# A graph layer's edge sort without its second array: paired destinations looked up by one-hot products, and eight instead of four message groups made within the sums

### What is the reference?

```python
key = (x[dst] @ Wk + bk).reshape(-1, H, DH)
msg = (x[src] @ Wm + bm).reshape(-1, H, DH)
query = (x[src] @ Wq + bq).reshape(-1, H, DH) / sqrt(DH)
scores = sum(query * key, axis=2)
alpha = softmax of scores over the edges of one source, times their count
out = segment_sum(msg * alpha, dst, N)
h = relu(batchnorm(out @ W1 + b1))
y = layernorm(x + (h @ W2 + b2))
```

### Which lines change?

The sort carries one array instead of two, and the two-array moves behind it carry two instead of three. The destinations of the paired edges are then no longer known from the sort: for each of 84 columns a product spreads the edge numbers over the partitions, VectorE compares them to make a one-hot matrix, products with the two halves of `dst` in bf16 pick the rows, and VectorE chooses the tile and sums. This is done two columns to a unit, in 42 units, seven ahead of each query block. All six query blocks now come first, then the twelve key blocks. 15 instead of 19 message groups come ahead of the pairs and eight instead of four within the sums; the third of the three later turns of the weights moves behind the second group of the sums.

```diff
-EARLY = 19
-PLACE = 17
-SHADE = 24
-EXTRA = {8: 24, 11: 25, 14: 26, 17: 27}
+UNITS = PT
+EARLY = 15
+PLACE = 13
+SHADE = 20
+EXTRA = {3: 20, 6: 21, 9: 22, 12: 23, 15: 24, 18: 25, 21: 26, 24: 27}
 BLANK = 6
-SOONER = 3
+REST = [(g, k) for g in range(SHADE, TILES // U) for k in range(U)]
+MID_SOFTMAX, BEHIND_WEIGHTS, AHEAD_OF_ENDS = 4, 10, 28
+QUERIES = 20
+LOOK = 26
...
+        look = span(big, LOOK)
+        at_row = look[0:2 * PT, 0:P // 2].bitcast(BF16)
+        hot = [look[:, P // 2 + i * P:P // 2 + (i + 1) * P].bitcast(BF16) for i in range(2)]
+        dst16 = [look[:, 320 + i * TILES // 2:320 + (i + 1) * TILES // 2].bitcast(BF16) for i in range(2)]
+        dst_part = look[:, 320 + TILES:320 + 2 * TILES].bitcast(I32)
+        looked = look[:, 320 + 2 * TILES:320 + 2 * TILES + 2 * PT]
+        query = [span(big, QUERIES + j) for j in range(PG)]
+        columns = [(a, j * U + k) for j in range(PG) for a in range(2) for k in range(U)]
...
+        told = [PS[2][:, a:a + 2 * P] for a in (0, 512)]
+        found = [PS[3][:, a:a + 2 * TILES] for a in (0, 512)]
...
+            return k < PG
+
+        def pair_ps(k):
+            p = 0 if is_query(k) else k % 2
+            return PS[2 * p], PS[2 * p + 1]
...
-            pool.wait_ge(tables, 1)
+            pool.wait_ge(queries_set, 1)
...
                 for k in range(BLOCKS):
                     if k >= 2:
                         pool.wait_ge(p_turned, k - 1)
-                    fetch(k % 2, pair_i[:, k % 3, :], (k // 3) * U, p_in[k % 2])
+                    n = k - PG
+                    if is_query(k):
+                        fetch(k % 2, pair_i[:, 0, :], k * U, p_in[k % 2])
+                    else:
+                        pool.wait_ge(keys_set, n + 1)
+                        fetch(k % 2, pair_i[:, 1 + n % 2, :], (n // 2) * U, p_in[k % 2])
                 step.skip(SORT)
 
             for g in range(EARLY, SHADE):
                 fetch_messages(g)
+
+            def fetch_rest(first, past):
+                for g, k in REST[first:past]:
+                    if k == 0:
+                        pool.wait_ge(m_turned, slot_before(g) + 1)
+                    fetch(slot_of(g), src_i, g * U, m_in[slot_of(g)], k, k + 1)
+            fetch_rest(0, MID_SOFTMAX)
...
-                pool.wait_ge(a_out, 16 * 2 * SENT)
                 step.skip(2 * SORT)
-            pool.sem_inc(a_all, 1)
-            late = pool.value_load(late_i[0:1, 0:1], min_val=0, max_val=ROWS + 2)
-
-            pool.wait_ge(m_turned, slot_before(SHADE) + 1)
-            fetch(slot_of(SHADE), src_i, SHADE * U, m_in[slot_of(SHADE)], 0, SOONER)
+
+            fetch_rest(MID_SOFTMAX, BEHIND_WEIGHTS)
             for n in range(1, 4):
                 pool.wait_ge(laid_added, n + 1)
                 split_weights(pool, step, whole, n)
                 pool.sem_inc(rest_split, 1)
 
-            for g in range(SHADE, GROUPS - 1):
-                fetch_messages(g, SOONER if g == SHADE else 0)
-            left = GROUPS - 1
-            pool.wait_ge(m_turned, slot_before(left) + 1)
+            late = pool.value_load(late_i[0:1, 0:1], min_val=0, max_val=ROWS + 2)
+            fetch_rest(BEHIND_WEIGHTS, AHEAD_OF_ENDS)
+            sent = AHEAD_OF_ENDS
...
-                k = g - BLANK
-                if k < U:
-                    pool.indirect_dma_start(out=rows[:, slot_of(left), k * D:(k + 1) * D], out_offset=None, in_=x[:, :],
-                                            in_offset=column(src_i, left * U + k)).then_inc(m_in[slot_of(left)], 16)
+                more = min(len(REST) - sent, 2 - g % 2)
+                fetch_rest(sent, sent + more)
+                sent += more
...
-            for n in range(4):
+            def keep_weights(n):
                 act.wait_ge(at_made, n + 1)
                 act.activation(alpha_t[0:96, n * GW:(n + 1) * GW], turned_weights[n], ACT.Identity)\
                    .then_inc(at_kept, 1)
+            for n in range(3):
+                keep_weights(n)
             for g in range(GROUPS - 2):
+                if g == 1:
+                    keep_weights(3)
...
-            (lo0, hi0), (lo1, hi1) = halves(va, 0), halves(va, 1)
+            lo0, hi0 = halves(va, 0)
             step(dve.tensor_copy(lo0, seqno))
-            step(dve.tensor_copy(lo1, key))
             dve.wait_ge(pay_made, 1)
-            high(pay, t1[:, 0:SORT], dd, [hi0, hi1])
+            high(pay, t1[:, 0:SORT], dd, [hi0])
             step(dve.tensor_copy(cols[:, :], col_i[:, :]))
-            v = sort(va, vb, 2, (same_before, same_behind, count_late, keep_late))
-            (lo0, hi0), (lo1, _) = halves(v, 0), halves(v, 1)
+            v = sort(va[:, 0:SORT], vb[:, 0:SORT], 1, (same_before, same_behind, count_late, keep_late))
+            lo0, hi0 = halves(v, 0)
...
-                step(dve.copy_predicated(moved[:, :, 0:n], going[:, s:WIDE].unsqueeze(1).to_broadcast([P, 3, n]),
+                step(dve.copy_predicated(moved[:, :, 0:n], going[:, s:WIDE].unsqueeze(1).to_broadcast([P, 2, n]),
...
+            dve.wait_ge(placed_pe, 3)
+            step(dve.tensor_copy(at_row, PS[1][0:2 * PT, 512:512 + P]))
             step.settle()
             dve.sem_inc(tables, 1)
+            step(dve.tensor_scalar(dst_part, dst_i[:, :], 255, None, ALU.bitwise_and))
+            step.settle()
+            step(dve.tensor_copy(dst16[1], dst_part))
+            step(dve.tensor_tensor(dst16[0], dst_i[:, :], dst_part, ALU.subtract))
+            step.settle()
+            dve.sem_inc(dst_split, 1)
...
+                def light(u):
+                    dve.wait_ge(unit_told, u + 1)
+                    if u >= 2:
+                        dve.wait_ge(unit_found, u - 1)
+                    dve.tensor_scalar(hot[u % 2], told[u % 2], signs[:, 5:6], None, ALU.is_equal).then_inc(hot_made, 1)
+
+                def choose(u):
+                    dve.wait_ge(unit_found, u + 1)
+                    for i in range(2):
+                        c = 2 * u + i
+                        a, t = columns[c]
+                        out = found[u % 2][:, i * TILES:(i + 1) * TILES]
+                        dve.scalar_tensor_tensor(out, cols[:, 0:TILES], place[:, 1, a, t:t + 1], out, ALU.is_equal,
+                                                 ALU.mult, accum_out=looked[:, c:c + 1]).then_inc(chosen, 1)
+
+                def set_keys(n):
+                    a, t = columns[n * U]
+                    dve.wait_ge(chosen, (n + 1) * U)
+                    dve.tensor_copy(pair_i[:, 1 + a, t:t + U], looked[:, n * U:(n + 1) * U]).then_inc(keys_set, 1)
+
+                light(0)
+                for u in range(UNITS):
+                    if u + 1 < UNITS:
+                        light(u + 1)
+                    for n in range(2 * PG):
+                        if 2 * u - 2 < (n + 1) * U <= 2 * u:
+                            set_keys(n)
+                    choose(u)
+                set_keys(2 * PG - 1)
...
-            for a in range(6):
+            for a in range(4):
...
+                def tell(u):
+                    if u >= 2:
+                        pe.wait_ge(hot_made, u - 1)
+                    for i in range(2):
+                        a, t = columns[2 * u + i]
+                        c = a * PT + t
+                        last = pe.matmul(told[u % 2][:, i * P:(i + 1) * P],
+                                         identb[0:2 * PT, c:c + 1].to_broadcast([2 * PT, P]), at_row,
+                                         start=True, stop=True)
+                    last.then_inc(unit_told, 1)
+
+                def find(u):
+                    pe.wait_ge(hot_made, u + 1)
+                    if u >= 2:
+                        pe.wait_ge(chosen, 2 * (u - 1))
+                    for i in range(2):
+                        for half in range(2):
+                            last = pe.matmul(found[u % 2][:, i * TILES:(i + 1) * TILES],
+                                             hot[u % 2][:, i * P:(i + 1) * P], dst16[half],
+                                             start=half == 0, stop=half == 1)
+                    last.then_inc(unit_found, 1)
...
+                tell(0)
+                tell(1)
                 for k in range(BLOCKS):
                     p = k % 2
+                    if is_query(k):
+                        for u in range(k * U, (k + 1) * U):
+                            find(u)
+                            if u + 2 < UNITS:
+                                tell(u + 2)
                     pe.wait_ge(p_in[p], 16 * U * (k // 2 + 1))
+                    if k <= PG:
+                        hold(pe, "pe", px_kept, k)
+                    elif k == PG + 1:
+                        pe.wait_ge(hot_made, UNITS)
+                        pe.wait_ge(chosen, 2 * UNITS)
                     if k >= 2:
                         pe.wait_ge(px_kept, k - 1)
-                    flip(PS[2 * p], rows[:, p, :]).then_inc(p_turned, 1)
-                    if k >= 1 and not is_query(k - 1):
```

(120 more changed lines are left out.)

7 lines of the change are left out of this document (2 added, 5 removed).

### Where does the old version spend its time?

One profiled execution on the slowest core, in us unless ns is written; L12 is line 12 of the kernel. 1 busy time (PEld: TensorE's weight loads), 2 busy tenths in 40 slices (PEclk: granted clock), 3 DMA queues, 4 the chain that ended last, 5 costly groups with the idle time before them and its releaser, 6 DMA issues. The chain is left out here.

```text
span 850.9 us, 8302 instructions
## 1 busy us (share of the span) xinstructions
PE 573.9 (67%) x2105; PEld 337.5 (40%) x2105; DVE 597.3 (70%) x1742; ACT 290.8 (34%) x532; POOL 605.2 (71%) x681
## 2 busy tenths in 40 slices
PE   1555555554667776576899467876878787787962
PEld 0222222232344553353444334443645455455631
DVE  5999999976100111037899589897399999999995
ACT  0112212111111111103200124676366767677554
POOL 7777777776677777677577677654677777777771
PEclk9975555556756556665899697999799998999996
DMA  2544435323111111224600255654379999999965
GB/s 60 165 137 164 153 136 178 134 93 131 41 53 54 53 53 51 45 96 140 263 2 2 45 150 144 180 174 154 122 273 399 368 376 374 374 377 377 380 238 183
DMA packets 47621, 146.61 MB, mean 172 GB/s; under 512 B 17007, under 2 KB 24892, under 8 KB 47564
## 3 DMA queue, kind: packets, MB, share of 16 engines
q1 hardware_dynamic: 22056, 67.97, 23.5%
q10 hardware_dynamic: 7748, 47.81, 14.2%
q0 software_dynamic: 17760, 30.20, 12.1%
HBM read 84.96 MB, written 64.14 MB: 175 GB/s over the span
## 5 line engine op out<-in xcount | busy, mean ns | idle before, releaser
L563 POOL DMA_INDIRECT rows<-in_x,src_i x189 | 190.8, 1010 | 61.9 <-issue 59.6
L674 POOL DMA_INDIRECT z_d<-big,out_i x182 | 178.4, 980 | 65.1 <-issue 54.7
L563 POOL DMA_INDIRECT rows<-in_x,pair_i x126 | 120.6, 957 | 47.7 <-issue 43.3
L1653 PE MATMUL ps<-ident,rows 128*128 128x128 f32 x322 | 68.5, 377 | 93.6 <-DMA rows<-in_x,src_i 51.2
L1653 PEld LDWEIGHTS ps<-ident,rows 128*128 128x128 f32 x322 | 53.8, 195 | 134.6 <-DMA rows<-in_x,src_i 69.5
L823 ACT ACTIVATE room<-room,lnsm 128x128 f32<-128x128 f32 x208 | 82.4, 481 | 2.2 <-DVE lnsm L1618 2.2
L1444 DVE SCALAR_TENSOR_TENSOR ringB<-ps,bkc,zring 128x896 f32<-128x896 f32 x12 | 13.8, 1151 | 80.5 <-PE ps L1649 80.5
L1648 PE MATMUL ps<-ringA,wm 128*128 128x512 f32 x56 | 53.3, 1052 | 23.7 <-ACT ringA L697 21.2
L1585 DVE BATCH_NORM_STATS2 lnst<-room 128x6 f32<-128x128 f32 x322 | 64.6, 278 | 0.8
L1610 DVE TENSOR_TENSOR room<-room,ps 128x512 f32<-128x512 f32 (+1 forms) x92 | 51.1, 612 | 16.7 <-PE ps L1933 16.7
L697 ACT ACTIVATE ringA<-ps 128x896 f32<-128x896 f32 x24 | 22.0, 917 | 117.5 <-PE ps L1653 117.5
(11 more groups left out here) (395 smaller groups left out, 1181.6 us busy)
## 6 DMA issues: line engine op xcount, KB each, us to landing
z_d<-zring ACTq DMA_DIRECT2D x24, 896.0 KB, 3.8
room<-in_x SPq DMA_DIRECT2D x22, 896.0 KB, 6.8
y<-room ACTq DMA_DIRECT2D x22, 896.0 KB, 5.8
rows<-z_d SPq DMA_DIRECT2D x14, 896.0 KB, 8.9
ringB<-z_d SPq DMA_DIRECT2D x7, 896.0 KB, 7.4
zring<-z_d SPq DMA_DIRECT2D x6, 896.0 KB, 12.5
room<-last_d SPq DMA_DIRECT2D x22, 224.0 KB, 3.5
zring<-in_x SPq DMA_DIRECT2D x5, 896.0 KB, 6.7
```

Source lines behind the costliest of these rows:

```text
L563: pool.indirect_dma_start(out=rows[:, slot, k * D:(k + 1) * D], out_offset=None, in_=x[:, :], in_offset=column(table, t + k)).then_inc(don ...
L674: pool.indirect_dma_start(out=z_d[:, :], out_offset=at, in_=group(big, g)[:, k * D:(k + 1) * D], in_offset=None, bounds_check=N - 1, oob_i ...
L1653: last = pe.transpose(out[:, k * P:(k + 1) * P], data[:, k * P:(k + 1) * P], ident[:, :])
```

### What were the times without the change?

| | |
|---|---|
| median of three runs | 853.17 us (849.44 to 857.1) |
| profiled execution | 852.71 us, span 850.9 us |
| busy: GpSimd, VectorE, TensorE, ScalarE | 605.2, 597.3, 573.9, 290.8 us |
| VectorE busy in 50 to 100, 200 to 250, 250 to 300 us | 47.77, 10.16, 4.94 us of 50 |
| TensorE busy in 250 to 300 us, granted clock there | 35.60 us of 50, 0.57 |
| GpSimd busy in 250 to 300 us | 37.81 us of 50 |

### Faster or slower?

The kernel now needs 2.3% less time.

The changed kernel takes 832.0 us (830.55 to 835.17, median of four) against 853.0 us before: ratio 0.977, 95% interval 0.974 to 0.980. Its profiled execution has a span of 830.9 us.

| stage, from the start of one event to that of the next | before, us | after, us | difference |
|---|---|---|---|
| start to first pair gather | 194.1 | 150.2 | -43.9 |
| to last pair gather | 164.7 | 177.6 | +12.9 |
| to first scatter of weights | 52.4 | 51.9 | -0.5 |
| to first product of GpSimd in the sums (group 6) | 102.6 | 102.8 | +0.2 |
| to its last product | 72.0 | 81.4 | +9.4 |

What follows compares the result with a forecast made beforehand. It took one chain to bound the kernel: GpSimd's gathers, softmax after the last pair block, weight scatter, sums. Pairs starting near 157 us, less lookups, left 13 to 15 us, sums roughly even: 839 us from 853.0, range 818 to 860.

Steps and rivals of the forecast that it cites:

- a shorter sort: VectorE, ahead of the pairs: one array sorted, 117 steps of two fewer save some 31 us, transposes, signs, copies, products 10 more.
- 28 fewer gathers: GpSimd's message stage ahead of the pairs: 28 gathers leave at 1.32 us each, 37 us saved.
- the lookups: 42 units between query blocks, from near 177 us; queries end near 248, keys near 347 us against 360.
- the start: First pair gather: near 157 us instead of 194.1, as the savings of sort and gathers fit each other.
- the extras: Message groups made within the sums: three groups with one take 10.8 us, 3.2 us each without; four more cost about 5 us.
- the weight turn: Ahead of the sums: three instead of four weight turns roughly repay the about 5 us of the four more extras.
- 13 to 15 us of gain: What is left at the end of the key gathers, near 347 us against 360, after the lookups' cost.
- VectorE's part: The sort ahead of the query columns: some 31 us from steps and an estimated 10 from transposes, signs, copies and products.
- A block with seven units: Pair stage, TensorE and VectorE: seven lookup units and a query block make 12 us against 9.2 us of gathering.
- A unit: One lookup unit: a 256-column comparison (0.43 us) and two of 196 (0.36 us each), about 1.2 us of VectorE.
- the block that interrupts the units: Each query block stops the lookup units while flip, copy and product run, some 5 us at that stage's half clock.
- The forecast's strongest way to be wrong: Lookup units at 2 us make a query block 18 us; keys end 25 us later than before, time near 875 us.

### Why was the prediction right?

The forecast was 839 us, from a shorter sort and 28 fewer gathers ahead of the pairs, less what the lookups cost, with the sums about even. The time was 832.0 us. The direction and the mechanism held; four terms were mis-sized, two that made the forecast too slow (the start, the lookups) and two that made it too fast (the extras, the weight turn). That the sum came within 7 us is in part luck: at the last pair gather 13 to 15 us of gain were forecast and 31 us were there, and behind it nothing was forecast to be lost and 11 us were.

- **Main cause.** The gain is the earlier start of the pair gathers, 150.2 instead of 194.1 us, which reaches the end nearly one for one less what is given back later. It takes both halves. With the 28 gathers put back and the short sort kept, the pairs started at 188.6 us and the kernel took 860.0 us, slower than the 853.0 before. With the second array put back into the sort and the gathers still moved, GpSimd waited 33.6 us for VectorE, the pairs started at 187.6 us, and the kernel took 877.1 us (one run). Before, VectorE wrote the query columns at 190.0 us and GpSimd was through with its queue at 191.8 us, so shortening either alone leaves the other in its place.
- **The start of the pairs, forecast near 157 us, was 150.2.** The 28 gathers themselves were worth the 37 us counted (28 x 1.33); but some 2.3 us in which GpSimd waited for a late signal of VectorE went too, as the changed kernel signals the query columns by themselves, and the 105 gathers that stayed were 1.29 instead of 1.33 us apart, another 4 us, whose cause is open. VectorE's part was forecast 41 us earlier and came 46.9 us earlier (the query columns are written at 143.2 instead of 190.0 us). A min or max fell from 426 to 298 ns, as counted; with the second array put back alone the columns came 42.5 us later, so the rest of the sort was counted too low.
- **The lookups beside the query blocks, the largest error.** From the first unit to the end of the queries 71 us were forecast (177 to 248 us), and it took 62.2 us (168.9 to 231.1 us). A block with seven units was priced at 12 us, with TensorE at the half clock it had in the pair blocks; it took 10.6 us on average and 10.1 us once settled. A unit took 1.07 instead of 1.2 us of VectorE, which is 5.5 us over the 42 units. The rest is the block that interrupts the units. Its flip, copy and product were put at some 5 us at the half clock, and only 3.6 us of them are in the 12 us (seven units at 1.2 us are 8.4). VectorE waited 4.98 us for the one such block that ran at a granted clock of 0.50, and 2.40 us for each of the other four. The small products raised the clock: it was 0.89 in the stretch of the lookups, with 314 matmuls in 62 us, and 0.67 in the same stretch with the lookups left out, with 100 matmuls. The Trainium skill, page "TensorE: Matmul & The Clock Gate", section "What's actually happening", says that the default state is throttled and that activity releases it; the trace agrees with these two numbers.
- **The lookups are not free, as forecast.** The pair stage, from the first pair gather to the last, grew from 164.7 to 177.6 us. With the lookups left out (keys gathered for the wrong nodes) it took 161.5 us and the kernel 819.0 us, so they cost 13 us.
- **The four more extras in the sums, forecast at 5 us, took 9.4 us** from GpSimd's first product (group 6) to its last, though only three of the four more lie in that stretch. A turn of three groups with an extra takes 10.76 us, as forecast from the trace before; but GpSimd's two products and three gathers for two groups take 7.4 us, 11.1 us for three groups, and bind as well. Without those gathers the stretch fell from 81.4 to 78.8 us only, against 72.0 us with four extras: the extras' chain accounts for some 6.8 us and the gathers for the remaining 2.6. The forecast priced every extra alike and put the last one's place at nothing: its message is made three groups ahead of its use, where it was ten, and the step to the last product took 6.7 instead of 3.1 us (5.4 us without the gathers). No run took the extras' work on TensorE and ScalarE away with the gathers kept, so the split is read from the one side.
- **The weight turn moved behind the first groups, forecast to give 5 us back, gave some 3 us, and the same stage lost them again.** From the first scatter of weights to GpSimd's first product in the sums it was 102.6 us before and 102.8 us after. Within it, VectorE's second and third weighing lie 4.15 instead of 7.22 us apart, which is the turn's gain. Against it, the extra behind group 3 makes one step 5.98 instead of 4.17 us, and the first weighing begins 73.5 instead of 71.8 us behind the first scatter (73.2 to 73.5 us in every run that has the change). There the scattered weights are read back while six gathers run, where before three waited until the scatters had landed; that the gathers delay the read-back is likely and not shown.
- **The forecast's strongest way to be wrong**, units of 2 us with both engines waiting for each other and 875 us in all, did not come: in a unit VectorE has no gap, and only TensorE waits, 0.44 us.
- From the last product of the sums to the end 267.1 us passed instead of 265.0. The four runs with an edit have 264.8 to 265.9 us there, so this is no more than executions differ by.

### What carries over to other kernels?

Where two engines arrive together at the point that starts the next stage, price a change by the later of the two after it: here 44 us came only because the sort (46.9 us) and the gather queue (41.6 us) were shortened by nearly the same amount. Work that is moved out of the way has to be priced in the place it goes to, on every engine that it takes with it: the groups cost their chain of turn, copy and product, their gathers filled the one engine that had slack there, and the one that is made last has to be ready before its use. Small products put into the gaps of a slow-clocked stage can change the clock of everything around them: here the turns of five of the six query blocks took 0.93 or 0.94 us, where the first pair block of the old stage showed 1.75 us, so a price read from the old stage was too high.

### What was not expected of the hardware?

- The same turn and product of a query block ran in the lookup stretch at a granted clock of 0.89 (1.00 from 200.82 us on); in the pair blocks before it was 0.61. Seven turns took 0.93 or 0.94 us in five of the six query blocks and 1.70 us in the second; at the first pair block before they took 1.75 us.
- An accumulating operation on VectorE shows a second instruction, the read of the accumulator, 0.14 us; two in a row start 0.33 us apart though each is listed with 0.42 us, so a unit's three operations fit into 1.07 us.
